# Audio tower on one core: the stages around the Fourier attention run batch by batch inside its loop

## What was changed

A batch has 16 units. While batch b's units run, each engine also does, at fixed steps of the 16 units, the preparation of batch b+1 and the projection, second layer norm, gate and expert of batch b-1. Only batch 0's preparation stands before the core and only batch 7's projection and expert behind it. The layer norm's scale of these stages moves from VectorE to GpSimd (power -0.5 and one Newton step), normalising, range rounding and the copies of values to ScalarE; the biases of convolution, projection and expert become a one-row matmul. Each batch's pieces are stored separately, `num` and `den` get buffers of their own, attention's two halves are issued together in odd units, and the side work uses PSUM bank 7.

TensorE:

```diff
+            def convolve(b):
...
+                for u in range(2):
+                    o = bank[SIDE][:, u * C:(u + 1) * C]
+                    for t in range(5):
+                        rows = P if t < 4 else CIN
+                        nc.tensor.matmul(o, xs[j][0:rows, u * P + 2 * t:u * P + 2 * t + P], conv_w_sb[0:rows, t, :],
+                                         start=(t == 0), stop=False)
+                    mm = nc.tensor.matmul(o, ones[0:1, :], conv_b_sb[:, :], start=False, stop=True)
+                mm.then_inc(conv_done, 1)
...
+            def side(u):
+                b, step = u // UB + 1, u % UB
+                t = b - 2
+                if 0 < b < B:
+                    if step == 0:
+                        convolve(b)
+                    if step == 4:
+                        turn_batch("in", b)
+                    if step == 5:
+                        project_qk(b)
+                    if step == 6:
+                        project_v(b)
+                if t >= 0:
+                    if step == 6:
+                        turn_batch("o", t)
+                    if step == 7:
+                        project_o(t)
+                    if step == 11:
+                        turn_batch("ffn", t)
+                    if step == 12:
+                        gate(t)
+                    if step == 15:
+                        expert(t)
...
-            for u in range(-1, NUNIT + 6):
+            for u in range(-1, UB * (B + 1)):
                 this, nxt = 0 <= u < NUNIT, u + 1 < NUNIT
                 if this:
                     fill(u, "dB", taken["nB"], u)
...
                     fill(u + 1, "dA", act_done["d0"], u + 2)
-                if 0 <= u - 5 < 2 * NHEAD:
-                    attend((u - 5) // 2, (u - 5) % 2)
+                if u % 2 == 1 and 0 <= u - 5 < 2 * NHEAD:
+                    attend((u - 5) // 2)
+                if u >= 0:
+                    side(u)
                 if this:
                     fill(u, "dC", *((act_done["n0"], u + 2) if nxt else (taken["nC"], u)))
```

GpSimd (`first_left` and `third_piece` are a 128x512 subtraction each; the operands of `layer_scale` are 128x2):

```diff
+            def layer_scale(k, b):
...
+                nc.gpsimd.tensor_tensor(ve, v, eps_col[:, :], ALU.add).then_inc(s, 1)
+                pool.wait_ge(s, n + 1)
+                nc.gpsimd.tensor_tensor(y, ve, pow_col[:, :], ALU.pow).then_inc(s, 1)
...
+            def side(u):
+                b, step = u // UB + 1, u % UB
+                t = b - 2
+                if 0 < b < B:
+                    if step == 2:
+                        layer_scale("in", b)
+                    if step == 7:
+                        first_left(b, 1)
+                    if step == 9:
+                        third_piece(b, 1)
+                        first_left(b, 0)
+                    if step == 11:
+                        third_piece(b, 0)
+                if t >= 0:
+                    if step == 9:
+                        layer_scale("ffn", t)
```

VectorE (`place` is one of four places between the products of a unit):

```diff
+            def side(u, place):
+                b, step = u // UB + 1, u % UB
+                t = b - 2
+                at = (step, place)
+                if 0 < b < B:
+                    if at in ((1, 1), (1, 2)):
+                        moments("in", b, place - 1, h_made)
+                    if at in ((1, 3), (1, 4)):
+                        aggregate("in", b, place - 3)
+                    if at == (8, 1):
+                        reduce_args(b)
+                    if at == (8, 2):
+                        clip_args(b)
+                if t >= 0:
+                    if step == 4:
+                        divide_o(t, place - 1)
+                    if at == (7, 4):
+                        add_attention(t)
+                    if at in ((8, 3), (8, 4)):
+                        moments("ffn", t, place - 3, attn_added)
+                    if at in ((9, 1), (9, 2)):
+                        aggregate("ffn", t, place - 1)
+                    if at == (12, 4):
+                        gate_logits(t)
...
+                    if at == (15, 4):
+                        add_expert(t)
+                if t >= 1 and at in ((0, 1), (0, 2)):
+                    last_stats(2 * t - 2 + place - 1)
```

ScalarE's `side(u)` stands at the end of a unit:

```diff
+                    if step == 0:
+                        keep_h(b)
+                    if step == 3:
+                        normalise("in", b)
...
+                    if step == 6:
+                        keep_values(b)
+                        half_turns(b)
+                        first_piece(b, 1)
...
+                    if step == 13:
+                        gate_exp(t)
```

More of the change, by code:

```diff
@@ L148, in build @@
         weight4 = [sb(f"weight4_{i}", [P, 2, L]) for i in range(2)]
-        all_t = qk[:, 0, 0, :]
+        o_den = sb("o_den", [P, H, 2])
+        o_rec = sb("o_rec", [P, H, 2])
         tok_sum = sb("tok_sum", [P, B])
[L153 to L159, removed]
-        gate_col = sb("gate_col", [P, B])
[L161 to L168, removed]
+        lg0 = sb("lg0", [1, E0])
+        ex0 = sb("ex0", [1, E0])
+        top0 = sb("top0", [1, 8])
+        idx0 = sb("idx0", [1, B, 8], U32)
+        sm0 = sb("sm0", [1, 4])
+        gate0 = sb("gate0", [1, B])
+        gate_col = sb("gate_col", [P, B])
+        w_sel = [sb(f"w_sel{i}", [P, C]) for i in range(2)]
+        b_sel = [sb(f"b_sel{i}", [1, C]) for i in range(2)]
+        q1, k1 = ([t[:, z, :].rearrange("p (a t) -> p a t", a=4) for z in range(2)] for t in num)
+        v1 = [den[0][:, z, :].rearrange("p (a t) -> p a t", a=2) for z in range(2)]
+        all_t = den[1][:, :, :].rearrange("p a n -> p (a n)")
+        o1 = eight[:, 0, 0, :]
+        o1_t = eight[:, 0, 1, :].rearrange("p (a t) -> p a t", a=4)
+        route = eight[:, 1].rearrange("p a n -> p (a n)").rearrange("p (i t e) -> p i t e", i=8, t=NT)
         neg_max = sb("neg_max", [P, 16])
@@ L181, in build @@
         w_pad_t = sb("w_pad_t", [P, P])
-        hid = [qk[:, 1, 0, i * 4 * P:(i + 1) * 4 * P] for i in range(4)]
+        hid = [sb(f"hid{i}", [P, 4 * P]) for i in range(4)]
         s_ones = sem("s_ones")
@@ L286, in _ @@
             load(conv_w_sb[0:CIN, 4, :], conv_w[8], s_w, 0)
[L287 to L295, removed]
+            load(conv_b_sb[:, :], conv_b.rearrange("(a n) -> a n", a=1), s_w, 0)
             for j in range(NOP):
@@ L300, in _, with store_piece @@
                                  q_rows).then_inc(op_mask, 16)
[L302 to L305, removed]
+            for b in range(1, NX):
+                load_x(b)
+            def store_piece(b, s, p):
+                heads = slice(b * H, (b + 1) * H)
+                sp.wait_ge(piece_made[s][p], b + 1)
+                sp.dma_start(q_dram[s, p, heads].rearrange("g (d t) -> (g d) t", d=DH),
+                             piece[s][p][:, 0, :]).then_inc(piece_out[s][p], 16)
+                sp.dma_start(k_dram[s, p, heads].rearrange("g (d t) -> (g d) t", d=DH),
+                             piece[s][p][:, 1, :]).then_inc(piece_out[s][p], 16)
             def load_operands(i):
@@ new lines, in _ @@
+            sp.wait_ge(op_mask, 16 * 4 * NOP)
+            sp.wait_ge(op_one, NOP)
+            for b in range(B):
+                for s, p in ((1, 0), (0, 0), (1, 1), (1, 2), (0, 1), (0, 2)):
+                    store_piece(b, s, p)
+                for s, p in ((1, 0), (0, 0), (1, 1), (1, 2), (0, 1), (0, 2)):
+                    sp.wait_ge(piece_out[s][p], 32 * b + 32)
+                for g in range(H):
+                    load_operands(b * H + g)
+                    if g == 1 and b >= 2:
+                        load_expert(b - 2)
+                if b + NX < B:
+                    load_x(b + NX)
@@ L365, in _ @@
                            allow_small_or_imprecise_dtypes=True).then_inc(r_iota, 1)
[L369 to L374, removed]
-                    nc.gpsimd.tensor_tensor(qk[:, 1, :, t], qk[:, 1, :, t], piece[p][1][:, :, t], ALU.subtract).then_inc(sub_pool, 1)
+            pool.wait_ge(consts_set, 5)
@@ L398, in quotient @@
                     ratios(i - 1)
+                side(2 * i + 2)
                 pool.wait_ge(scale_done, i + 1)
@@ L413, in quotient @@
                 nc.gpsimd.tensor_tensor(num_x[:, :, :], num_f[:, :, :], den_f[:, ::-1, :], ALU.mult).then_inc(num_x_done, 1)
+            layer_scale("in", 0)
+            for s in (1, 0):
+                first_left(0, s)
+                third_piece(0, s)
+            side(0)
+            side(1)
             for i in range(NHEAD):
                 quotient(i)
+                side(2 * i + 3)
             ratios(NHEAD - 1)
+            for u in range(NUNIT + 2, UB * (B + 1)):
+                side(u)
         @block.scalar
@@ L474, in _, with two, keep_h, normalise @@
-            act.wait_ge(recip_set, 1)
+            act.wait_ge(consts_set, 5)
+            act.wait_ge(s_rpow, 4)
+            def two(a):
+                return a.rearrange("p (u c) -> p u c", u=2)
+            def keep_h(b):
+                act.wait_ge(conv_done, b + 1)
```

(171 more changed lines are left out.)

501 lines of the change are left out of this document (181 added, 320 removed).

## The computation

```python
h = conv1d(x) + bias                                   # (8, 256, 128)
h = h + fourier_attention(layernorm(h))                # 8 heads of 16: s = prod_d sin(R*(q-k))/(q-k);
                                                       # attn = s**4 / (sum s**4 + 1e-6); projection + bias
h = h + gate * expert_of_batch(layernorm(h))           # one of 16 experts per batch, by the mean over tokens
h = h + softmax_attention(layernorm(h)) + layernorm(h) # 8 heads of 64
h = h + top2_experts_of_token(layernorm(h))            # 8 experts, 2 per token
```

## Baseline

| what | value |
| --- | --- |
| time, median of 3 | 1655.04 us (1654.44 to 1657.05) |
| profiled execution, its own time | 1655.15 us |
| its span | 1653.4 us |
| busy TensorE / VectorE / ScalarE / GpSimd | 1127.7 / 1278.3 / 978.0 / 989.8 us |
| mean granted clock of TensorE | 0.629 |
| chain that ended last: TensorE / GpSimd / VectorE | 32% / 25% / 24% of the span |

### Profiler output for the unedited kernel

The page is one execution under the profiler, slowest core; times in us unless marked ns, Lnnn a source line. Parts: engine busy times, 40 slices in busy tenths (PEclk is TensorE's granted clock), DMA queues, the critical chain, the costliest instruction groups (busy, mean ns, idle before and its releaser), DMA issues.

```text
span 1653.4 us, 18668 instructions
## 1 busy us (share of the span) xinstructions
PE 1127.7 (68%) x5016; PEld 553.6 (33%) x5016; DVE 1278.3 (77%) x1731; ACT 978.0 (59%) x1348; POOL 989.8 (60%) x597
## 2 busy tenths in 40 slices
PE   6505666666666666666666666664549999996998
PEld 5401222222222222222222222221336666674776
DVE  1479999999999999999999999997544555554332
ACT  0357777777777777777777777775222333432332
POOL 1046999999999999999999999999000000000000
PEclk9855555555555555555555555555557999996999
DMA  5040000000000000000000000000000000000000
GB/s 135 28 131 11 8 5 8 6 7 7 6 8 6 8 7 6 8 5 8 6 6 8 6 8 6 7 3 0 0 26 1 1 1 0 0 1 0 1 0 26
DMA packets 29311, 21.24 MB, mean 13 GB/s; under 512 B 5552, under 2 KB 25872, under 8 KB 29232
## 3 DMA queue, kind: packets, MB, share of 16 engines
q1 hardware_dynamic: 23264, 16.76, 3.7%
q10 hardware_dynamic: 5968, 3.58, 0.8%
HBM read 12.99 MB, written 7.34 MB: 12 GB/s over the span
## 4 chain that ended last, share of the span: by engine, by line
PE 32%; POOL 25%; DVE 24%; issue 13%; ACT 3%; DMA 1%; SPq 1%; DVEq 0%; POOLq 0%; ACTq 0%; PEldq 0%
DVE rest L705 10%; DVE qk L712 8%; POOL qk L379 5%; PE pair L1178 5%; POOL qk L409 5%; POOL qk L402 4%; PE pair L1306 4%; PE pair L1297 3%; PE pair L1196 3%; PE pair L1185 3%; PE pair L1067 3%; POOL den_f L379 2%; POOL ratio L386 2%; POOL num_f L379 2%; POOL num_x L413 2%
## 5 line engine op out<-in xcount | busy, mean ns | idle before, releaser
L1067 PE MATMUL pair<-q_op,k_op 10*128 10x512 bf16 x2048 | 532.0, 603 | 422.5 <-DVE rest L705 201.0
L712 DVE SCALAR_TENSOR_TENSOR qk<-pair,qk 128x1024 f32<-128x1024 f32 x384 | 457.4, 1205 | 46.9 <-PE pair L1067 46.9
L492 ACT ACTIVATE pair<-pair 128x1024 f32<-128x1024 f32 x384 | 373.6, 1007 | 165.4 <-PE pair L1067 162.1
L705 DVE SCALAR_TENSOR_TENSOR rest<-pair,rest 128x1024 f32<-128x1024 f32 x384 | 445.2, 1215 | 2.4 <-ACT pair L492 2.4
L1067 PEld LDWEIGHTS pair<-q_op,k_op 10*128 10x128 bf16 x2048 | 94.1, 99 | 802.8 <-DVE rest L705 322.2
L379 POOL TENSOR_TENSOR qk<-rest 128x1024 f32<-128x1024 f32 x64 | 150.7, 2355 | 38.9 <-DVE rest L705 38.8
L379 POOL TENSOR_TENSOR qk<-qk 128x1024 f32<-128x1024 f32 x64 | 150.3, 2349 | 25.1 <-DVE qk L712 25.1
L409 POOL TENSOR_TENSOR qk<-qk 128x1024 f32<-128x1024 f32 x64 | 150.9, 2357 | 0.0
L402 POOL TENSOR_TENSOR qk<-qk 128x1024 f32<-128x1024 f32 x64 | 150.4, 2350 | 0.0
L1077 PE MATMUL pair<-v_ext,weight 128*128 128x17 f32 x512 | 132.2, 380 | 17.1 <-ACT weight L508 17.1
L1077 PEld LDWEIGHTS pair<-v_ext,weight 128*128 128x128 f32 x512 | 118.5, 322 | 71.6 <-issue 53.7
(11 more groups left out here) (167 smaller groups left out, 1483.4 us busy)
## 6 DMA issues: line engine op xcount, KB each, us to landing
k_op<-k_pieces SPq DMA_DIRECT2D x256, 12.0 KB
q_op<-q_pieces SPq DMA_DIRECT2D x256, 12.0 KB
q_pieces<-piece SPq DMA_DIRECT2D x12, 256.0 KB, 2.3
k_pieces<-piece SPq DMA_DIRECT2D x12, 256.0 KB, 2.8
xs<-in_x SPq DMA_DIRECT2D x16, 64.0 KB, 4.1
w_sb<-in_w ACTq DMA_DIRECT2D x1, 1024.0 KB
out<-h SPq DMA_DIRECT2D x1, 1024.0 KB, 5.1
q_op<-in_q_rows SPq DMA_DIRECT2D x16, 40.0 KB
```

The source lines that it names most:

```text
L492: nc.scalar.activation(a[:, :], a[:, :], ACT.Sin).then_inc(act_done[c], 1)
L705: nc.vector.scalar_tensor_tensor(n, pair[PAIR[c]][:, :], scale, n, ALU.mult, ALU.mult).then_inc(taken[c], 1)
L712: nc.vector.scalar_tensor_tensor(d, pair[PAIR[c]][:, :], 1.0, d, ALU.mult, ALU.mult).then_inc(taken[c], 1)
L1067: mm = nc.tensor.matmul(a[:, t * 512:(t + 1) * 512], k_op[j][r:r + ROWS, lane, par * P:(par + 1) * P], q_op[j][r:r + ROWS, :, lane, :], st ...
```

## Expected

The prediction took the core as bound by VectorE and GpSimd, with TensorE a third free. From 1655 us it subtracted 119 us of serial work and added 82 us paid back in the core: 1618 us, range 1560 to 1662.

## Timing with the edit

Change in run time: +6.5%.

The changed kernel takes 1759.23 us (1758.12 to 1762.8) against 1654.74 us of the kernel before: ratio over all runs 1.0648, 95% interval 1.0601 to 1.0694 (the two medians alone make 1.063). The profiled execution has a span of 1761.0 us against 1653.4 us, 107.6 us more.

A forecast was written before the change was run, and what follows sets the result against it.

The forecast's parts named there:

- The gain of the serial parts: Preparation of seven batches before the core and work behind it leave the serial path: 76 plus 43, together 119 us gained.
- 42 us for batch 0: Before the core: only batch 0's preparation remains, about 42 us to the first Fourier fill instead of 118.4, gaining 76 us.
- Behind the core 43 us: After the core: only batch 7's projection, gate, weight fetch and expert remain, about 20 us in place of 62.
- The added work: Inside the core: moved work gives GpSimd some 9 us and VectorE some 7 us more per batch.
- the price of this work inside the core: In the core: added work, partly absorbed by idle time, costs 11 us per batch, 82 us over seven and a half batches.
- a convolution burst: On TensorE in the core: 12 convolution matmuls in one burst of about 5 us per batch hold back fills.
- The prediction's own case for a slower kernel: In the core: GpSimd's 9, VectorE's 7 and TensorE's burst in series, 18 us per batch, 135 in all, 1671 us; slower 0.14.

## Afterwards

### Why the prediction was wrong

Forecast were 1618 us and a faster kernel; it takes 1759.23 us, 6.5% more than before.

**The gain of the serial parts was right in kind, 111 us instead of 119 between the points that were named.** The time to the first Fourier fill was to fall by 76 us and fell by 67.6 (118.4 to 50.8). The forecast gives no parts of its 42 us for batch 0, but a wait of the size of the missing 8 us lies at the beginning: the matmuls of batch 0's convolution end at 16.4 us, and the copy behind them starts with its table load at 24.4 us, because ScalarE's own queue issues weight loads until 24.1 us. The chain of waits of the kernel after shows it (start us, us, what; L475 issues the loads, L510 is the copy).

```profile
...
8.12 2.44 ACTq L475
10.79 10.45 ACTq L475
...
23.77 0.32 ACTq L475
24.40 1.28 ACT L510
25.69 0.38 ACT h L510
```

Behind the core 43 us were forecast; from the division of the last sums to the layer norm of the softmax stage it is 43.8 us less (65.6 to 21.8), or 40.7 us counted from ScalarE's last copy of a chunk d0, of which each unit has one.

**The added work was sized right for the two engines it was counted for.** Forecast were 9 us per batch on GpSimd and 7 on VectorE; the busy times of the core rose by 64.5 and 55.8 us for seven batches, 9.2 and 8.0 each.

**The step that failed is the price of this work inside the core, taken as 11 us per batch and 82 us in all.** It came from taking the core as bound by VectorE and GpSimd, so that only their extra work, less some of their idle time, would cost, and TensorE, a third idle, would cost little beyond a convolution burst; ScalarE's new work was put at nothing, without a reason. A batch went from 127.8 to 158.5 us, 31 us more, and the core from 1011.3 to 1228.1 us, 217 us more. VectorE's share of busy time fell from 96 to 82% of a 500 us stretch and GpSimd's from 94 to 81%: neither bounds the new core.

**The main cause: the core is a chain that passes through all four engines, and most of the side work on them is added to it in series.** In a unit TensorE fills the chunks, ScalarE copies some and takes the sines of others, VectorE multiplies them and frees their buffers for the next fills, and GpSimd folds the products; an engine that is idle in this is waiting for the one before it in the chain, and an instruction put in its queue just ahead of the awaited one delays everything behind. In the kernel before, the chunk filled behind the place of TensorE's side work (dC) was used 0.04 to 0.14 us after its fill, median over the units: no room. The runs that cut side work down show what each engine's part cost. With TensorE's side matmuls cut down the kernel took 1690.42 us and the core was 66.6 us shorter, 94% of the 70.5 us of work taken out, though VectorE and GpSimd did all their work. With GpSimd's cut down it took 1747.05 us, the core 14.6 us shorter for 31.6 us of work; with ScalarE's and VectorE's cut down 1719.18 us, 37.1 us for 54.2. With all three it took 1632.8 us, ratio 0.9907 to the kernel before and so under its time, and the core was 120.5 us shorter. The three single cuts make 66.6 + 14.6 + 37.1 = 118.3 us, so they add up, as work in series does. TensorE has the largest part.

**Idle time counts only where it lies.** The convolution of six batches, cut into four pieces of 1.7 us each, cost 4.0 us a batch, where the burst had cost 5.0, while the pieces stood between the same two fills (1752.05 us against 1759.23, within the interval). Moved to the start of the unit, in front of a chunk that in the kernel before was used only 1.5 us after its fill, the same matmuls cost 0.1 us a batch, and the kernel took 1730.35 us.

**The prediction's own case for a slower kernel**, the work of VectorE and GpSimd in series with TensorE's convolution burst, named the mechanism, but with 18 us per batch and 1671 us. It left out ScalarE altogether (68 us more in the core, 9.7 per batch, among it two table loads of 1.28 us around the exponential in each batch) and counted of TensorE only the convolution (5 of 15.9 us per batch). It also priced VectorE's work by its length alone: the clip of the arguments and the first step of the division took 1.1 and 1.0 us longer in the core than outside it, waiting for GpSimd.

What stays open: with all side work cut down a batch still takes 141.3 us, against 127.8 before the change. How much of the 13.5 us over the kernel before is the length of the short instructions and how much their waits on each other was not tried. Nor was a kernel that puts all of TensorE's side work at the start of the unit.

### What to carry to other kernels

Before work is put into the idle time of a loop, ask of each place whether what comes next in that queue is awaited: the time from the end of an instruction to the start of its user is the room there, the engine's idle share is not. Where the engines of a loop hand buffers on with 0.1 us to spare, they form a chain, and work put in at such a place is paid for on whichever engine it runs. In this loop small pieces at a place with room were all but free, and the same pieces at the other place cost four fifths of the burst. When busy shares of all engines fall and the time rises, look for work in series rather than for a new bound.

### What the runs showed of the hardware

The granted clock of the core reads 0.50 (1.2 GHz) before and 1.00 (2.4 GHz) after, yet the fills take 603 ns and 604 ns. In both traces the engine that waits for a fill starts 0.04 us after its recorded end. So here that record tells nothing of the speed of the fills, and the clock has no part in what they cost. The Trainium skill, page "TensorE: Matmul & The Clock Gate", section "Seeing it yourself", warns that these events in a trace have been observed to be unreliable; the two rows agree with that.

The clip of the arguments on VectorE (128x512, in place) and the first step of the attention's division (128x16) have these times in the source views of the kernel after (shortest, median, longest in ns):

```profile
L790 DVE TENSOR_SCALAR arg<-arg x8: 427/1524/1530, 37.3 to 1083.5; 128x512 f32<-128x512 f32 x8
L797 DVE TENSOR_SCALAR o_den<-o_raw x8: 175/1144/1149, 243.8 to 1315.0; 128x16 f32<-128x16 f32 x8
```

The clip before the core, which started while GpSimd was idle, took 0.43 us; the others, with GpSimd at work, 1.52 us. The division's step took 0.18 us behind the core; in it, 1.14 to 1.15 us six times and 0.56 us once. This is a wait and not a slower pace: each of the seven clips ended 0.28 to 0.29 us after the GpSimd operation that was running when it started, and each of the seven division steps 0.03 us after it, the one of 0.56 us too, which had started later in that operation. The Trainium skill, page "VectorE: DVE Perf Modes", says in the section "Mode 2×_2P — use both read ports for one tensor" that such an operation may read through both ports, and in "Two Vector instructions with no wait between them" that the second read interface is shared with GpSimd. The trace is in line with it; that the shared interface is the cause no run here isolated.
